# Graph layer with the W1 product moved ahead of the edge sum

### What is the reference?

```python
def _L0_gnn_ref(x, edge_index, W1, b1, W2, b2):
    src, dst = (edge_index[0], edge_index[1])
    agg = jax.ops.segment_sum(x[src], dst, num_segments=N_NODES)
    h = x + agg
    h = jax.nn.relu(h @ W1 + b1)
    h = h @ W2 + b2
    return jax.nn.relu(h)
...
x = x + _L0_gnn_ref(_layernorm(x), edge_index, W1, b1, W2, b2)
x = x + lstm(_layernorm(x)[None], ...)[0]   # one sequence of 6250 steps, hidden size 512
```

### What does the change do?

W1 is taken out of the graph part. The table part now subtracts the mean on ScalarE, turns the rows on TensorE, splits them, multiplies by W1 in three fp32r products, and scales each row of the result by one over its deviation on the way to the table. It works on two blocks per load, with four loads held. The graph part adds the sum to the block's own row of that table, turns it, and biases and cuts it straight from PSUM. One-hot matrices are made four at a time into sixteen places. The two turned tiles and each of the four gate banks have a PSUM bank of their own. Some steps change places in the weave.

```diff
-LOAD_BLOCKS = 5
+HOTS = 4
+LOAD_BLOCKS = 2
...
+            def center(n):
+                e.wait_ge(s_minus, n + 1)
+                e.activation(xin(n), xin(n), ACT.Identity,
+                             bias=minus[0:L, n // LB % 2, n % LB:n % LB + 1]).then_inc(s_center, 1)
+            def high(n):
+                e.wait_ge(s_turned, n + 1)
...
+                e.activation(cT[n % 2].high[:, :, :], turned[n % 2][:, :, :], ACT.Copy).then_inc(s_high, 1)
+            def scaled(n):
...
+                e.wait_ge(s_product, n + 1)
+                e.activation(xout[0:L, g % 2, n % LB, :], product[n % 2][0:L, :], ACT.Copy,
+                             scale=rs[0:L, g % 2, n % LB:n % LB + 1]).then_inc(s_table, 1)
...
+            def turn(n):
+                e.wait_ge(s_center, n + 1)
...
+                for k in range(K):
+                    t = e.transpose(turned[n % 2][:, k, :], xin(n)[:, k * P:(k + 1) * P], ident[0:L, 0:L])
+            def multiply(n):
...
+                for k in range(K):
+                    for weights in (W1p.high, W1p.low):
+                        e.matmul(product[n % 2][0:L, :], cT[n % 2].high[:, k, :], weights[:, k, :],
+                                 start=(k == 0 and weights is W1p.high), stop=False, skip_group_check=True)
+                e.wait_ge(s_low, n + 1)
+                for k in range(K):
+                    m = e.matmul(product[n % 2][0:L, :], cT[n % 2].low[:, k, :], W1p.high[:, k, :],
+                                 start=False, stop=(k == K - 1), skip_group_check=True)
...
+            for n in range(BLOCKS):
+                if n + 1 < BLOCKS:
+                    turn(n + 1)
+                multiply(n)
...
-        turned = pb(ctx, "rows_turned", [P, K, L])
-        mid = [pb(ctx, f"mid{n}", [P, K // 2, L]) for n in range(2)]
-        gps = [pb(ctx, f"gps{n}", [P, PAIR]) for n in range(2)]
+        hin_turned = pb(ctx, "hin_turned", [P, K, L])
+        z_turned = pb(ctx, "z_turned", [P, K, L])
+        gps = [pb(ctx, f"gps{n}", [P, PAIR]) for n in range(BANKS)]
...
-                    e.activation(hinT[:, :, :], turned[:, :, :], ACT.Copy).then_inc(s_hinT, 1)
...
+                    for m in range(K):
+                        e.activation(between_T[:, m, :], hin_turned[:, m, :], ACT.Relu,
+                                     bias=b1c[:, m:m + 1]).then_inc(s_relu, 1)
...
                 some(0, 3)
-                if layers:
-                    e.wait_ge(s_hinT, i)
-                    for m in range(K):
-                        for k in range(K):
-                            mm = e.matmul(mid[m // 2][:, m % 2, :], W1s[:, k, m * P:(m + 1) * P], hinT[:, k, :],
-                                          start=(k == 0), stop=(k == K - 1))
...
-                some(3, 6)
                 if layers:
                     for k in range(K):
                         if k % 2 == 0:
-                            e.wait_ge(s_h1[k // 2], i)
+                            e.wait_ge(s_h1, i * 2 - (1 - k // 2))
...
+                some(3, 6)
...
-                e.tensor_scalar(onehot[j % RING][:, :], node_id[:, :], slabs[j // SLAB][:, j % SLAB, 1:2].bitcast(F32),
-                                None, ALU.is_equal).then_inc(s_hot, 1)
+                at = j % SLAB
+                e.tensor_tensor(onehot[:, j:j + HOTS, :],
+                                node_id[:, :].rearrange("p (o l) -> p o l", o=1).to_broadcast([P, HOTS, L]),
+                                slabs[j // SLAB][:, at:at + HOTS, 1:2].bitcast(F32).to_broadcast([P, HOTS, L]),
+                                ALU.is_equal).then_inc(s_hot, 1)
```

More of the change, by code:

```diff
@@ L43 @@
 PARTS = 4
+HOTS = 4
 NOBODY = 2.0 ** 24
-LOAD_BLOCKS = 5
+LOAD_BLOCKS = 2
+BELOW_AT, INSIDE_AT = 8, 16
 ROUGH = 2
@@ L123, in program @@
                                   .to_broadcast([P, HALF]), s_w))
-            table_part(nc, x, src, dst, edges, table, loads, W2, Wh, Wx, W2s, s_w12, s_wx, ident, ranges,
-                       s_passed, sb, pb, sem, N, D, E, TILES, BLOCKS, TPP, TROWS)
-            graph_part(nc, x, edges, table, x1_rows, gate_rows, Wx, W1s, W2s, b1c, b2r, bgr, s_w, 16 * (2 + 8),
+            table_part(nc, x, src, dst, W1, W2, edges, table, loads, Wh, Wx, W2s, s_wx, ident, ranges,
+                       s_passed, sb, pb, sem, N, D, E, K, TILES, BLOCKS, TPP, TROWS)
+            graph_part(nc, x, edges, table, x1_rows, gate_rows, Wx, W2s, b1c, b2r, bgr, s_w, 16 * (2 + 8),
                        Wh, s_wh, gate_columns, ident, ranges,
@@ L173, in rsqrt_on_vector, with table_part @@
         last.then_inc(s_ready, 1)
-def table_part(nc, x, src, dst, edges, table, weight_loads, W2, Wh, Wx, W2s, s_w12, s_wx, ident, ranges,
-               s_passed, sb, pb, sem, N, D, E, TILES, BLOCKS, TPP, TROWS):
+def table_part(nc, x, src, dst, W1, W2, edges, table, weight_loads, Wh, Wx, W2s, s_wx, ident, ranges,
+               s_passed, sb, pb, sem, N, D, E, K, TILES, BLOCKS, TPP, TROWS):
     LB = LOAD_BLOCKS
-    K = D // P
     GROUPS = BLOCKS // LB
-    assert GROUPS * LB == BLOCKS and GROUPS % 2 == 0
+    HELD = 4
+    LEAD = LB + 1
+    L = LANES
+    assert GROUPS * LB == BLOCKS
     x_v = x.rearrange("(g j p) d -> g p j d", j=LB, p=LANES)
@@ L189, in table_part, with xin @@
     ETILE = LANES
-    LAYER_2_AT, GATES_AT = 2, 4
-    ON_VECTOR = 2
-    QUAD = 4
+    W2_AT, GATES_AT = 6, 10
+    GATE_CHUNKS = 4 * K
     with ExitStack() as ctx:
-        xin = sb(ctx, "xin", [P, 2, LB, D])
+        held = sb(ctx, "held", [P, HELD, LB, D])
+        def xin(n):
+            return held[0:L, n // LB % HELD, n % LB, :]
+        W_stage = sb(ctx, "W_stage", [P, K, D])
+        W1p = Parts(*(sb(ctx, f"W1_{part}", [P, K, D], F32R) for part in ("high", "low")))
         xout = sb(ctx, "xout", [P, 2, LB, D])
-        stats = sb(ctx, "stats", [P, LB, 6])
+        cT = [Parts(*(sb(ctx, f"cT{n}_{part}", [P, K, L], F32R) for part in ("high", "low"))) for n in range(2)]
+        stats = sb(ctx, "stats", [P, 2, 6])
         mv = sb(ctx, "mv", [P, 2, LB, 2])
@@ L226, in table_part @@
         inside_t = pb(ctx, "inside_t", [1, BLOCKS])
-        s_x = [sem(ctx, f"s_x{n}") for n in range(2)]
+        turned = [pb(ctx, f"turned{n}", [P, K, L]) for n in range(2)]
+        product = [pb(ctx, f"product{n}", [P, D]) for n in range(2)]
+        s_x = [sem(ctx, f"s_x{n}") for n in range(HELD)]
         s_out = [sem(ctx, f"s_out{n}") for n in range(2)]
         s_raw = sem(ctx, "s_raw")
+        s_stage = sem(ctx, "s_stage")
+        s_w1_low = sem(ctx, "s_w1_low")
         s_pairs = sem(ctx, "s_pairs")
@@ L238, in table_part @@
         s_own = sem(ctx, "s_own")
+        s_minus = sem(ctx, "s_minus")
+        s_center = sem(ctx, "s_center")
+        s_turned = sem(ctx, "s_turned")
+        s_high = sem(ctx, "s_chigh")
+        s_low = sem(ctx, "s_clow")
+        s_product = sem(ctx, "s_product")
+        s_table = sem(ctx, "s_table")
         s_var = sem(ctx, "s_var")
@@ L251, in _, with load_group @@
         def _(e):
+            def load_group(g):
+                spread(e, held[0:L, g % HELD], x_v[g], s_x[g % HELD])
+            load_group(0)
+            e.dma_start(W_stage[:, :, :], W1.rearrange("(k p) c -> p k c", p=P)).then_inc(s_stage, 16)
+            load_group(1)
             e.dma_start(raw_i[:, 1, :], dst.rearrange("(p n) -> p n", p=TROWS)).then_inc(s_raw, 16)
             e.dma_start(raw_i[:, 0, :], src.rearrange("(p n) -> p n", p=TROWS)).then_inc(s_raw, 16)
[L255 to L270, removed]
+            load_group(2)
+            with nc.allow_non_contiguous_dma(reason="small bias column"):
+                for to, of, loaded in weight_loads:
+                    e.dma_start(to, of).then_inc(loaded, 16)
+            load_group(3)
+            e.wait_ge(s_w1_low, K)
+            e.dma_start(W_stage[:, :, :], W2.rearrange("(k p) c -> p k c", p=P)).then_inc(s_stage, 16)
+            for g in range(GROUPS):
+                if g + HELD < GROUPS:
+                    e.wait_ge(s_turned, (g + 1) * LB)
+                    load_group(g + HELD)
+                if g == 2:
                     e.wait_ge(s_pairs, 2)
@@ L298, in _ @@
                    allow_small_or_imprecise_dtypes=True).then_inc(s_ids, 1)
-            hold(e, s_passed, s_tile_no, 1)
+            hold(e, s_passed, s_below, 2)
             e.indirect_dma_start(
@@ L316, in _, with root_of @@
+                e.tensor_tensor(W2s.low[:, k, :], W_stage[:, k, :], W2s.high[:, k, :].bitcast(F32),
+                                ALU.subtract)
+            for m in range(GATE_CHUNKS):
+                e.wait_ge(s_w_high, 2 * K + m + 1)
+                e.tensor_tensor(gate_chunk(Wx.low, m), gate_chunk(Wh, m),
+                                gate_chunk(Wx.high, m).bitcast(F32), ALU.subtract)
         @block.scalar
         def _(e):
-            for g in range(GROUPS):
-                b = g % 2
+            def root_of(g):
@@ L320, in _ @@
                 e.wait_ge(s_var, g + 1)
```

(187 more changed lines are left out.)

132 lines of the change are left out of this document (43 added, 89 removed).

### What does the profiler show before the change?

How to read it: one execution, slowest core, us unless ns; L and a number is a source line. 1 busy time by engine, 2 the same in 40 slices (tenths; PEclk the granted TensorE clock), 3 DMA queues, 4 the chain that set the end, 5 groups by cost and what they waited for, 6 DMA issues and landing times.

```text
span 3234.8 us, 55772 instructions
## 1 busy us (share of the span) xinstructions
PE 2915.0 (90%) x12983; PEld 2165.7 (67%) x12984; DVE 2233.7 (69%) x6321; ACT 1594.3 (49%) x4237; POOL 1026.5 (32%) x989
## 2 busy tenths in 40 slices
PE   0189999999999999999899999999999999888886
PEld 0067777777777777777577666666777777555554
DVE  5467777777777777776666655556666666677776
ACT  3445455555555444443577666553444444344443
POOL 1456666666666666663000000000000000022222
PEclk9999999999999999999999999999999999899998
DMA  9777777777777777775666555544656666588785
GB/s 290 220 231 222 219 225 221 223 222 220 225 222 218 212 221 215 220 219 164 172 181 182 146 158 155 152 139 147 194 189 194 198 198 192 169 224 227 218 225 147
DMA packets 203387, 648.21 MB, mean 200 GB/s; under 512 B 47184, under 2 KB 68944, under 8 KB 172104
## 3 DMA queue, kind: packets, MB, share of 16 engines
q1 hardware_dynamic: 130538, 410.61, 42.1%
q0 software_dynamic: 72816, 237.24, 25.0%
HBM read 493.55 MB, written 154.16 MB: 200 GB/s over the span
## 4 chain that ended last, share of the span: by engine, by line
PE 41%; DMA 5%; DVE 4%; issue 1%; ACT 0%; SPq 0%; DVEq 0%
PE acc L1311 31%; DMA xg<-total_rows 5%; PE acc L1339 4%; PE hturn L1327 3%; PE acc L1336 2%; DVE total L1505 1%; DVE total L1503 1%; DVE c L1537 1%; DVE ic L1532 0%; DVE state L1519 0%; DVE fc L1525 0%; DVE W_low L1472 0%; SPq L149 0%; DVE h L1545 0%; ACT tc L1261 0%
## 5 line engine op out<-in xcount | busy, mean ns | idle before, releaser
L669 POOL DMA_INDIRECT rows<-ln_table,slab x800 | 867.4, 1084 | 482.2 <-DVE low_part L864 234.8
L1311 PE MATMUL acc<-W_high,state 128*125 128x512 f32 x3200 | 965.3, 408 | 26.8 <-DVE state L1519 18.7
L1311 PEld LDWEIGHTS acc<-W_high,state 128*125 128x125 f32 x3200 | 571.9, 187 | 224.0 <-ACT state L1216 63.0
L698 ACT ACTIVATE high<-rows 128x512 fp32r<-128x512 f32 x800 | 474.8, 624 | 362.0 <-DMA rows<-ln_table,slab 337.4
L864 DVE TENSOR_TENSOR low_part<-rows,high 128x512 fp32r<-128x512 f32 x800 | 518.9, 686 | 110.5 <-ACT high L698 108.5
L1180 POOL TENSOR_TENSOR out<-h,lx 125x512 f32<-125x512 f32 x50 | 64.0, 1281 | 1496.8 <-DVE h L1545 1496.8
L749 PE MATMUL agg<-high,onehot 128*125 128x512 f32 x800 | 338.9, 424 | 122.6 <-DVE low_part L864 122.3
L749 PE MATMUL agg<-low_part,onehot 128*125 128x512 f32 x800 | 320.7, 401 | 0.0
L1311 PE MATMUL acc<-W_low,state 128*125 128x512 f32 x800 | 316.0, 395 | 0.0
L1261 ACT ACTIVATE tc<-c 125x128 f32<-125x128 f32 x800 | 210.6, 305 | 166.7 <-DVE c L1537 147.2
L749 PEld LDWEIGHTS agg<-high,onehot 128*125 128x125 f32 x800 | 151.3, 189 | 190.8 <-issue 103.8
(11 more groups left out here) (203 smaller groups left out, 4252.7 us busy)
## 6 DMA issues: line engine op xcount, KB each, us to landing
xg<-gate_rows SPq DMA_DIRECT2D x150, 896.0 KB
gate_rows<-gout SPq DMA_DIRECT2D x100, 448.0 KB
total_rows<-total SPq DMA_DIRECT2D x50, 896.0 KB
xg<-total_rows SPq DMA_DIRECT2D x50, 896.0 KB
xg<-gate_rows SPq DMA_DIRECT2D x150, 104.0 KB
rows<-ln_table,slab POOLq DMA_INDIRECT x800, 4.7
lx<-x_rows POOLq DMA_DIRECT2D x50, 250.0 KB, 3.6
out_dram<-out POOLq DMA_DIRECT2D x50, 250.0 KB, 2.9
```

The source lines that it names most:

```text
L669: e.indirect_dma_start(out=rows[j % RING][:, :], out_offset=None, in_=table[:, :], in_offset=bass.IndirectOffsetOnAxis(ap=slabs[j // SLAB] ...
L698: e.activation(high[j % PARTS][:, :], rows[j % RING][:, :], ACT.Copy).then_inc(s_high, 1)
L1311: m = e.matmul(acc[n][0:L, :], stationary[:, k, :], weights[:, k, n // 2, n % 2].rearrange("p s c -> p (s c)"), start=begins, stop=(k == K ...
```

### What were the times without the change?

| | before |
|---|---|
| time, median of 3 runs | 3244.86 us |
| profiled execution: its own time, its span | 3236.46 us, 3234.8 us |
| PE, DVE, ACT, POOL busy in the whole span | 2915.0, 2233.7, 1594.3, 1026.5 us |
| last table store issued, first gather starts | 125.70 us, 136.37 us |
| busy from 600 to 1000 us: low parts (L864, 236) | 152.9 us, 686 ns each |
| busy from 600 to 1000 us: one-hots (L859, 240) | 54.5 us, 301 ns each |
| the same stretch: POOL idle before gathers, ended by a low part | 87.8 us |

### What happened to the run time?

New time over old: 1.0208, so slower.

The changed kernel took 3309.7 us (median of 8 runs, 3304.33 to 3314.68) against 3243.49 us for the kernel before (8 runs): a ratio of 1.0208, 95% interval 1.0192 to 1.0223. The profiled execution took 3314.48 us, its span is 3312.9 us against 3234.8.

What follows compares the result with a forecast made beforehand. The prediction took TensorE to bound the aggregation stage and transfers the table part before the change. From 3244.9 us it took off 130 for the graph blocks and added 72 for the table part: 3187 us, range 3145 to 3228.

Steps and rivals of the forecast that it cites:

- The table part: Table part: TensorE work of 3.4 us a block over 50 blocks, ending near 200 us, adds 72 us, all on the path.
- 10 us of stalls: Table part: some 10 us of stalls while VectorE does the edge ranges, counted in the end near 200 us.
- What TensorE would have left: Graph part: without W1's product, 3.75 us a block, TensorE keeps 22.9 us of work a block.
- I expect 24.1 us a block: 2.6 us off, over 50 blocks 130 us: Graph part: a block falls from 26.7 to 24.1 us, less than the 3.75 us removed, because the gathers come close.
- will jostle: Graph part: gathers needing 22.0 us a block and TensorE needing 22.9 get in each other's way; block expected at 24.1 us.
- the chain from the sum to W2 has less work beside it: Graph part: bias and W2 follow the sum over edges with less TensorE work between; no separate size given.
- The gathers as a second limit: Graph part: sixteen gathers, 1.075 us each and about 0.3 us to the next, need 22.0 us a block.
- The way to the other side: Graph part: gathers, their buffers freed late, hold blocks at about 26 us; 35 us off, 72 added, 3282 us; slower had chance 0.07.

### Why was the prediction wrong?

The time was forecast at 3187 us, faster by 57; it was 3309.7, slower by 66.

**The table part: right in the time.** The forecast was a table part bound by TensorE at 3.4 us a block, ending near 200 us where it had ended near 126, and costing 72 us (the two ends give 74), all on the path. Its last store was issued at 198.08 us, and the first gather started 69.6 us later than before (205.93 against 136.37 us). Nothing hid it. TensorE was busy all of the time from 80 to 180 us, at 3.25 us a block late in the part. The forecast's 10 us of stalls came too, but not where it put them, at VectorE's edge ranges: from 20 to 60 us TensorE was idle for 11 us, 10.2 of them in one wait while VectorE waited 13.9 us for rows of x.

**What TensorE would have left: right.** 22.9 us of work a block was forecast. The new trace gives 27.8 us less 3.1 idle and 1.95 lost to the clock, 22.75 us.

**"I expect 24.1 us a block: 2.6 us off, over 50 blocks 130 us": wrong, and this is the step that failed.** A block took 27.80 us where it had taken 27.38, and by the medians of the whole kernel the graph part saved next to nothing (66 us lost in all, 70 of them by the table part). (The 26.7 us that the forecast started from came of 480 matmuls of the W1 product, counted from 600 to 1000 us and put beside TensorE's time from 400 to 800 us; that is fifteen whole products put into 400 us. By the starts of the gathers a block took 27.1 us there, and 27.38 over all.) The removed work was turned into waiting. The forecast added up the engines' loads and allowed for gathers that "will jostle", and mentioned that the chain from the sum to W2 has less work beside it, but it did not lay the new order of VectorE against TensorE's. The change puts the low part of gather 8 behind the previous block's layer-norm chain on VectorE, while TensorE still does the visit of gather 8, which needs it, ahead of the eight gate matmuls that used to run under that chain. TensorE waits 2.7 us in each block (98.4 us in 1000, against 19.9), and in the block shown, 1.55 us after the wait, the granted clock falls to half for 3.2 us. Such a fall comes in nearly every block (35 in 1000 us), which costs 1.95 us a block.

**The main cause of the outcome** is this order, in a kernel that no longer has the W1 product to cover it: with nothing changed but the place of those eight matmuls the kernel took 3248.07 us, 62 us less, and with the one low part moved on VectorE instead 3264.42 us, 45 us less. The larger of the two is half of the 123 us between forecast and result. The order costs less where the product is still there: the kernel before, with its low part of gather 8 made late in the same way, took 3279.52 us, 38 us more than without. And with the order put right the missing product still shows: with the low part moved TensorE waits at the next visit instead, 59.3 us in 1000, against 17.1 at that visit in the kernel before. The rest of the result is the table part, 70 us, which the graph part was to pay for.

**That the wait costs clock as well as idle time** was shown by filling it: with eight useless matmuls a block in its place the kernel took 3268.5 us, 41 us less, and the clock of the graph part rose from 0.93 to 0.99. The page "TensorE: Matmul & The Clock Gate" of the Trainium skill says in its part on the HAM clock gate that "the default state is throttled, and activity releases the throttle". The trace agrees: with more matmuls in the same loop the mean granted clock rose from 0.93 to 0.99.

**The gathers as a second limit: right in kind, too small in size.** The forecast gave them 22.0 us against TensorE's 22.9 and took 1.2 us for the jostling. With TensorE's wait mostly covered a block still took 26.29 us, and ScalarE's waits for gathered rows rose from 80 to 256 us in 1000. Part of this is the pause ahead of a block's first gather, which the forecast left out of its 22.0 us: 6.3 us in the kernel before from one block's last gather to the next one's first, and 5.5 us here. The table of the kernel before shows it in another form, as 87.8 us of idle GpSimd in 400. The load of a block's edge list stood behind the store of x1 on one queue. With that load ahead as well the kernel took 3217.84 us (0.9904 of before) and a block 25.68 us; with that load alone ahead 3312.95 us, so in the changed kernel this limit lay hidden below TensorE's wait. Even this best kernel stands 1.6 us a block above the forecast, with 1.7 us saved of the 2.6, and why is not settled. TensorE still waits 1.1 us a block for low parts there.

**The way to the other side** was named as gathers freed late that hold a block at 26 us, for 3282 us. The time came out on that side, but by TensorE's wait and not by the gathers.

### What carries over to other kernels?

Where several engines are woven by hand, work taken from the bounding engine may also have been the cover of a wait. Here 3.7 us a block taken from TensorE was worth nothing until the wait that it had helped to cover was dealt with. Before the sum of loads, write down for each wait what work stands between it and what releases it, in both engines' orders. When one engine's order is changed (here the low parts grouped 8 to 10 instead of 6 to 8), change the partner's with it, so that independent work stands ahead of the wait. After the change, look whether the wait is gone or has only moved to the next visit. And a stall that comes once a loop should be priced with the clock it may cost, which the granted clock of that stretch shows.

### What did the runs show of the hardware?

With one wait of 2.7 us in the mean in each 27.8 us block, TensorE went from 2.4 to 1.2 GHz 35 times in 1000 us, nearly once a block, and the drop came after work had started again (1.55 us later in the block shown, for 3.2 us). Waits of 1.5 us in the mean, also one a block, went with 15 falls and a clock of 0.97 in one kernel (gate matmuls moved ahead of the wait) and with 2 falls and 0.99 in another (the kernel before with low part 8 late); what parts the two is open. Useless matmuls, placed where TensorE would wait, made a kernel faster by 41 us. Gathers of 128 rows of 512 float32 never started less than 1.24 us apart in any of these kernels.
